# Zero rows written from sixteen partitions, layer 1's table look-up and bias scaling moved, and six unread products before layer 0's first slot

### What does this kernel compute?

```python
# layer 0
logits = h @ Wr + br; probs = softmax(logits); topv, topi = top_k(probs, 2)
y = relu(h @ W1[e] + b1[e]) @ W2[e] + b2[e]          # hidden width 512, for the two experts of a token
x = x + gb * sum(topv * y)
# layer 1
top_vals, top_idx = top_k(softmax(h @ gate_w + gate_b), 2)
y = (silu(h @ w1[e] + b1[e]) * (h @ w3[e] + b3[e])) @ w2[e] + b2[e]      # hidden width 176
z = silu(h @ sw1 + sb1) * (h @ sw3 + sb3) @ sw2 + sb2                  # shared, width 352
x = x + gb * (sum(top_vals * y) + z)
```

### Which lines change?

The zero rows come from a tile of 16 partitions by 8 rows instead of 128 partitions by one row: a write of 128 rows has 16 pieces of 4,160 bytes instead of 128 of 520 bytes. Slots behind the last used one all point at one block of 128 zero rows, for which the table's entries are capped, instead of at 15 blocks; so the two writes at the start shrink from 975 KB to 65 KB each. In layer 1 TensorE looks a slot's expert up between the hidden product of the slot before and the transpose, and VectorE scales the output biases between two stages of the shared product. TensorE computes six 128x128x512 products in float32 after the transpose of the bias rows; nobody reads them.

```diff
-    ROWS = DUMMY + SPARE * P
+    ROWS = DUMMY + P
...
-        zeros = sb("zeros", [P, RW])
+        ZR = 8
+        zeros = sb("zeros", [P // ZR, ZR * RW])
...
-                    eng.dma_start(xs[l][bass.ds(n[i] + (a + i) * REGION, P), :], zeros[:, :]).then_inc(z_sent, 16)
+                    eng.dma_start(xs[l][bass.ds(n[i] + (a + i) * REGION, P), :].rearrange("(p k) w -> p (k w)", k=ZR),
+                                  zeros[:, :]).then_inc(z_sent, 16)
...
-                sp.dma_start(xs[l][DUMMY:ROWS, :].rearrange("(k p) d -> p k d", p=P),
-                             zeros[:, :].unsqueeze(1).to_broadcast([P, SPARE, RW])).then_inc(z_sent, 16)
+                sp.dma_start(xs[l][DUMMY:ROWS, :].rearrange("(p k) w -> p (k w)", k=ZR), zeros[:, :]).then_inc(z_sent, 16)
...
-            pool.memset(zeros[:, D:D + 1].bitcast(I32), NOWHERE)
+            pool.memset(zeros[:, :].rearrange("p (k w) -> p k w", k=ZR)[:, :, D:D + 1].bitcast(I32), NOWHERE)
...
-                dve.tensor_copy(tbl[:, :], value_row).then_inc(t_ready, 1)
+                dve.tensor_scalar(tbl[:, :], value_row, float(DUMMY), None, ALU.min).then_inc(t_ready, 1)
...
             shared_add(0)
+            dve.wait_ge(ld_w1, 96 * E)
+            link(dve.tensor_tensor(b2B[:, :].rearrange("p (e d) -> p e d", e=E), b2B[:, :].rearrange("p (e d) -> p e d", e=E),
+                                   gB[:, 1, 1, :].unsqueeze(1).to_broadcast([P, E, D]), ALU.mult))
             shared_gate(2)
...
-            dve.wait_ge(ld_w1, 96 * E)
-            link(dve.tensor_tensor(b2B[:, :].rearrange("p (e d) -> p e d", e=E), b2B[:, :].rearrange("p (e d) -> p e d", e=E),
-                                   gB[:, 1, 1, :].unsqueeze(1).to_broadcast([P, E, D]), ALU.mult))
             run_slots(dve, SLOTS, NX, [(1, biased), (2, gated), (0, None), (5, result1)], experts)
...
             pe.transpose(bank[:, 3, 0:E * C0], b1r[:, :], ident[0:E * C0, 0:E * C0]).then_inc(s_mod, 1)
+            for _ in range(6):
+                pe.matmul(bank[:, 4, :], ident[:, :], W2s[:, 0:512], start=True, stop=True)
             pe.wait_ge(s_mod_ready, 5)
...
-            run_slots(pe, SLOTS, NX, [(1, slot_hidden1), (0, slot_turn(1)), (3, slot_turn_act),
-                                      (4, slot_out1), (0, None)], experts)
+            run_slots(pe, SLOTS, NX, [(1, slot_hidden1), (0, None), (0, slot_turn(1)), (3, slot_turn_act),
+                                      (4, slot_out1)], experts)
```

More of the change, by code:

```diff
@@ L98, in build @@
     REGION = T + P
-    SPARE = SLOTS - TOPK * T // P
     DUMMY = E * REGION
-    ROWS = DUMMY + SPARE * P
+    ROWS = DUMMY + P
     RW = D + 2
```

### What does the profiler show before the change?

The page is one execution under the profiler, slowest core; times in us unless marked ns, Lnnn a source line. Parts: engine busy times, 40 slices in busy tenths (PEclk is TensorE's granted clock), DMA queues, the critical chain, the costliest instruction groups (busy, mean ns, idle before and its releaser), DMA issues.

```text
span 535.3 us, 11091 instructions
## 1 busy us (share of the span) xinstructions
PE 424.1 (79%) x2525; PEld 312.1 (58%) x2525; DVE 364.5 (68%) x1229; ACT 266.8 (50%) x713; POOL 250.6 (47%) x322
## 2 busy tenths in 40 slices
PE   4889730979999937889988988985668979999950
PEld 3667610979999933456555655553524547777730
DVE  6879950446666643989999999999444445656636
ACT  3357610435555515678676767864332225656620
POOL 3105772235544542436455845755565003655560
PEclk9999955789999976999999999999589989999995
DMA  8951356455677928622306200000021111222107
GB/s 252 284 100 58 85 108 148 147 170 173 192 211 208 328 74 211 140 53 45 99 15 143 59 6 17 21 2 20 22 65 55 46 35 35 72 77 79 46 13 235
DMA packets 65904, 55.53 MB, mean 104 GB/s; under 512 B 9676, under 2 KB 55293, under 8 KB 65714
## 3 DMA queue, kind: packets, MB, share of 16 engines
q1 hardware_dynamic: 58914, 44.83, 32.3%
q0 software_dynamic: 5056, 8.48, 4.7%
q10 hardware_dynamic: 1872, 1.52, 1.3%
HBM read 41.15 MB, written 15.60 MB: 106 GB/s over the span
## 4 chain that ended last, share of the span: by engine, by line
PE 39%; DVE 33%; issue 12%; DMA 6%; POOL 3%; SPq 3%; ACT 2%; DVEq 0%; POOLq 0%; ACTq 0%
PE bank L1559 8%; PE bank L1552 6%; PE bank L1567 6%; PE bank L1645 5%; PE bank L1707 4%; DVE qk_sums L1248 4%; DVE work L1241 3%; DVE big L1241 3%; DVE work L1285 3%; POOL sorted_tokens L747 3%; PE bank L1599 2%; DVE ln_stats L261 2%; PE bank L1544 2%; PE bank L1699 2%; DMA big<-in_W 2%
## 5 line engine op out<-in xcount | busy, mean ns | idle before, releaser
L756 POOL DMA_INDIRECT results<-work x94 | 91.7, 976 | 129.1 <-DVE work L1215 62.5
L1599 PE MATMUL bank<-late,work 128*128 128x512 f32 x192 | 93.7, 616 | 2.6 <-ACT work L910 2.4
L888 ACT ACTIVATE work<-bank,mcol 128x128 f32<-128x128 f32 x94 | 43.0, 458 | 80.1 <-PE bank L1544 79.8
L1552 PE MATMUL bank<-work,big 128*128 128x128 f32 x376 | 52.5, 285 | 0.0
L1195 DVE TENSOR_SCALAR work<-bank,b_columns 128x128 f32<-128x128 f32 x94 | 28.7, 346 | 34.6 <-PE bank L1552 34.5
L1599 PEld LDWEIGHTS bank<-late,work 128*128 128x128 f32 x192 | 33.8, 195 | 30.9 <-issue 26.8
L1567 PE MATMUL bank<-big,work 128*128 x376 | 51.4, 281 | 0.1
L1552 PEld LDWEIGHTS bank<-work,big 128*128 128x128 f32 x376 | 48.3, 201 | 0.1
L1567 PEld LDWEIGHTS bank<-big,work 128*128 128x128 f32 x376 | 47.4, 198 | 0.3 <-issue 0.3
L1202 DVE TENSOR_TENSOR work<-bank,bias_big 128x352 f32<-128x352 f32 x47 | 24.6, 524 | 32.4 <-PE bank L1559 31.9
L747 POOL DMA_INDIRECT sorted_tokens<-late,router_at x32 | 31.2, 976 | 27.1 <-DVE late L1144 17.9
(11 more groups left out here) (227 smaller groups left out, 985.1 us busy)
## 6 DMA issues: line engine op xcount, KB each, us to landing
big<-in_W SPq DMA_DIRECT2D x47, 256.0 KB, 2.8
work<-sorted_tokens SPq DMA_DIRECT2D x94, 65.0 KB, 1.9
big<-in_w SPq DMA_DIRECT2D x48, 88.0 KB
big<-results SPq DMA_DIRECT2D x16, 256.0 KB, 3.3
sorted_tokens<-zeros SPq DMA_DIRECT2D x2, 975.0 KB, 17.6
sorted_tokens<-zeros SPq DMA_DIRECT2D x24, 65.0 KB, 2.5
late<-in_WqkvbT SPq DMA_DIRECT2D x1, 1544.0 KB
results<-work POOLq DMA_INDIRECT x94, 2.2
```

The lines of the kernel that those rows point to most:

```text
L756: pool.indirect_dma_start(ys[l], bass.IndirectOffsetOnAxis(xg[b][:, D:D + 1].bitcast(I32), 0), yo[b], None, bounds_check=TOPK * T - 1, oob ...
L888: act.activation(xgT[b % 2], bank[:, ends[b % 2], 0:P], ACT.Identity, bias=scale_shift[0], scale=scale_shift[1]).then_inc(e_xTc, 1)
L1552: last = pe.matmul(hidden_half(b, c), w1r[t % NW][:, c * P:(c + 1) * P], xgT[b % 2], start=True, stop=True)
L1599: last = pe.matmul(bank[:, 2 * k + i, :], h3T[b], Wqkvb[:, k * HD + i * 512:k * HD + (i + 1) * 512], start=True, stop=True)
```

### How long did it take before?

| | before |
|---|---|
| median of 3 runs | 538.92 us (538.51 to 539.86) |
| the profiled execution's own time | 537.07 us |
| its span | 535.3 us |
| TensorE busy | 424.1 us (79%) |
| VectorE busy | 364.5 us (68%) |
| ScalarE busy | 266.8 us (50%) |
| GpSimd busy | 250.6 us (47%) |
| DMA packets, bytes | 65904, 55.53 MB |

### What did the forecast say?

The prediction took the wait for the last scatter, before SyncE issues the slots' loads, as the limit to shorten. Only the zero rows counted: 538.9 - 2.3 = 536.6 us, range 534.0 to 539.4 us.

### What happened to the run time?

The kernel needs nearly the same time, 0.38% more.

The change made the kernel slower. Over 42 runs of each, the changed kernel took 540.65 us (536.8 to 543.4) and the kernel before 538.27 us (536.2 to 542.6). The ratio is 1.0038, with a 95% interval of 1.0023 to 1.0053, which is about 2 us.

The account below looks back on a forecast made before the run.

Parts of the forecast that it names:

- The step on the zero rows: Before layer 0's first slot: larger pieces clear the queue sooner, the last scatter lands earlier, SyncE's issues move up; 2.3 us gained.
- The wait by which I explained why a faster start brings nothing: Layer 0's slot 8 already waits 2.75 us for its expert weights; a faster start only lengthens this.
- The step on the bias scaling: Layer 1's start: moving the 2.28 us scaling gains 0 to 0.3 us, since ScalarE's copy releases TensorE's third hidden product.
- The step on the look-up: Layer 1's steady slots: look-up is outside the loop and should stay hidden behind the 0.85 us product after the move.
- My rival of 0.1 us in each of 47 slots: Layer 1: moved look-up delays each transpose; with 1 us of lower clock before slot 8, 542.3 us; chance of slower 0.13.
- The step on the products: Before layer 0's first slot: six products fill TensorE's wait, first slots run at full clock; brings nearly nothing.

### Why was the prediction wrong?

I forecast 536.6 us, a gain of 2.3 us from the zero rows and nothing from the rest. The changed kernel took 540.65 against 538.27 us, ratio 1.0038 (1.0023 to 1.0053), and the forecast range did not hold it.

Each part of the change was also run alone and in every combination, which gave ten traces with the kernels before and after: five with the zero rows in small pieces, five with large ones.

**The main cause: the gain of 2.3 us did not come, because SyncE's own issuing took the place of the wait for the scatter, and the moves in layer 1 cost time.** Each part can be read from four pairs of kernels that differ in it alone. By the means of these pairs, the moves cost 0.32% (about 1.7 us, give or take 0.9), the zero rows cost 0.23% (about 1.2 us, give or take 0.9) and the six products nothing that can be told from zero. With the two moves alone the kernel took 539.34 against 538.35 us (ratio 1.0025, 1.0006 to 1.0045); with everything but the moves it was at 1.0005 (0.9982 to 1.0028).

**The step on the zero rows failed at SyncE: its chain did not move up by 2.3 us.** I said that larger pieces would be gone sooner, that the last scatter of sorted rows would land 2 to 3 us sooner, at 87 to 88 us instead of 89.9, and that SyncE's whole issue chain would move up with it. The scatter did land sooner. From its start to its landing are 5.3 to 7.1 us in the five traces with small pieces (mean 6.4) and 4.7 to 4.9 us in the five with large ones (mean 4.8), a gain of 1.6 us. Two pairs of kernels that differ in the zero rows alone show it in the profile's own rows, by the count and the median time to landing of the scatters under way from 80 to 86 us. With the moves alone, then with moves and zero rows; with moves and products, then with the whole change:

```profile
sorted_tokens<-late,router_at POOLq DMA_INDIRECT x5, 6.0
...
sorted_tokens<-late,router_at POOLq DMA_INDIRECT x5, 4.9
...
sorted_tokens<-late,router_at POOLq DMA_INDIRECT x4, 7.2
...
sorted_tokens<-late,router_at POOLq DMA_INDIRECT x4, 4.9
```

But the zero rows themselves were not gone sooner. The views of the DMA queues from 74 to 94 us show it. The first row of each is ScalarE's queue with packets, MB and its share of 16 engines, and it carries eight of the sixteen zero writes; the second is the queue of GpSimd's scatters; the third is SyncE's zero writes with KB each and the median time to landing. Before:

```profile
q10 hardware_dynamic: 1152, 0.53, 20.0%
q0 software_dynamic: 320, 0.67, 13.7%
...
sorted_tokens<-zeros SPq DMA_DIRECT2D x8, 65.0 KB, 5.3
```

With the zero rows alone changed:

```profile
q10 hardware_dynamic: 256, 0.53, 25.6%
q0 software_dynamic: 312, 0.63, 10.1%
...
sorted_tokens<-zeros SPq DMA_DIRECT2D x8, 65.0 KB, 5.2
```

The zero rows' packets fall from 1152 to 256, the bytes stay, and neither the engines' time for them nor the landing shrinks. Their share was 18.3 to 25.6% in the five traces with small pieces and 25.5 to 26.5% in the five with large ones; that of the scatters fell from 13.7 to 16.8% to 9.7 to 10.8%. From the first issue of a zero write on SyncE to the landing of the last of the sixteen are 11.3 to 14.4 us with small pieces and 13.7 to 13.9 us with large ones.

What took the gain away is the issue. These are SyncE's issues of eight zero writes, four expert weights and the first slots' rows, before and after (start, duration of the stretch):

```profile
74.71 4.62 SPq L515 DMA_DIRECT2D sorted_tokens<-zeros  x8
80.11 2.91 SPq L610 DMA_DIRECT2D big<-in_W  x4
90.83 3.61 SPq L603 DMA_DIRECT2D work<-sorted_tokens  x5
...
76.01 10.26 SPq L515 DMA_DIRECT2D sorted_tokens<-zeros  x8
87.63 3.28 SPq L610 DMA_DIRECT2D big<-in_W  x4
91.89 3.63 SPq L603 DMA_DIRECT2D work<-sorted_tokens  x5
```

The eight zero writes took 4.2 to 4.7 us in all five traces with small pieces and 9.7 to 10.4 us in all five with large ones. The first two of the eight took 0.34 to 0.36 us each with either size; the growth is in the later ones, up to 2.20 us each, when writes were already under way.

**So one wait was exchanged for another.** Before, SyncE had issued everything and waited for the last scatter. After, the scatter had landed before SyncE was through with its issues, with no wait for it in any of the five traces. From the end of the last scatter instruction to SyncE's first slot load are 5.3 to 7.1 us with small pieces (mean 6.3) and 5.9 to 6.4 us with large ones (mean 6.2). That is the chain that I had moved up by 2.3 us.

The first slot's load also took longer, 2.4 to 3.1 us from its issue to the transpose instead of 1.9 to 2.1 us. The likely reason, which no run here tests, is the four expert loads, which now went out only 1.3 to 4.6 us ahead of it instead of 6.7 to 12.0 us. From the last scatter to the first slot are 7.5 to 9.1 us with small pieces (mean 8.3) and 8.7 to 9.5 us with large ones (mean 9.0). But this 0.6 us does not last. Slot 8 waits for its expert weights in all ten traces, and its transpose starts 25.6 to 28.2 us after the last scatter with small pieces (mean 27.1) and 26.2 to 27.1 us with large ones (mean 26.7). The wait by which I explained why a faster start brings nothing swallows a slower one too. So up to slot 8 the zero rows show neither the gain of 2.3 us nor a loss.

The Trainium skill ("Perfetto Trace Analysis", "DMA Instruction — HWDGE (DVE, Sync)") says that a DMA-issuing instruction's profiled time covers the wait for the descriptor generator and the generating itself. I would have expected from this that fewer pieces issue faster; the traces show two issues as fast as before and then slower ones, and which part of their time grew no run here tells.

The Trainium skill's "DMA: Bandwidth & Descriptors", in "Rules for kernel authors", advises joining many small transfers into a large one. No run here tests that, since each write kept its 65 KB and only its pieces grew. For the pieces, these rows show no gain in the write's own time.

**The step on the bias scaling was right about the old place and did not look at the new one.** I counted 0 to 0.3 us of gain at the start of layer 1's slots. There was none: from the first transpose to the last product layer 1's slots took 81.6 us with the moves alone and 81.7 us in the kernel before. In its new place the 2.29 us of VectorE delay the gates of the shared product, and TensorE's next hidden products wait for the first gate. From the table to the last residual addition are 16.54 us in five traces without the move and 16.85 us in five with it: a sure loss of 0.31 us. The look-up moved alone leaves the 16.54 us, so this is the scaling's.

**The step on the look-up was right for the steady slots and missed the first one.** I said that it is outside the loop, and the period stayed at 1.60 us. But it used to stand behind the transpose and now stands ahead of it, so the first slot's transpose stands behind a table read that nothing hides. From the last addition to this transpose are 0.05 us before and 0.51 us after, in every trace with the look-up moved: a sure loss of 0.46 us. My rival of 0.1 us in each of 47 slots was the wrong form of this cost.

**The step on the products was right in its result, though not in its reason.** I expected the first slots at the full clock and the gain lost in the wait of slot 8. The clock did rise from half to full at 84 us. But the last of them ended at 87.5 us, TensorE then idled for 6.8 us, and the stage from 92 to 96 us, with the first slot's transposes, was at half clock as before. Slot 8 still waited for its weights, until 112.66 us. Taking the products out of the changed kernel left it at 1.0069 (1.0043 to 1.0095), no faster than with them (1.0056, 1.0028 to 1.0084).

**What stays open.** The sure part of the moves is 0.31 + 0.46 = 0.77 us, or 0.14%, and the four pairs that differ in the moves gave 0.32%, with 0.17% either way. Whether the other 0.18% is real, for example because the longer wait ahead of layer 1's slots lets the clock fall there more often, is not shown: in ten traces that clock fell after seven such starts, in two of four kernels with neither move and in five of six with the look-up moved, which is too few. The zero rows' 0.23% has no place in the traces: nothing of it is left at slot 8, and in layer 1, where sixteen zero writes took SyncE 10.1 to 10.4 us instead of 8.8 us, the way from the table to the first slot is, in kernels alike in their moves, the same to 0.01 us with either size of pieces.

**Why the two profiles could not be read against each other.** Two executions of the very same changed kernel differ by more than the whole loss in single stages. In the profile of the changed kernel some of the first products of layer 1's slots ran at half clock, as they did in the profile of the kernel before. These are their stages from 440 to 445 us, before and after (length, busy PE, PEld, DVE, ACT and POOL, clock, DMA share, GB/s):

```profile
440.00:445.00 5.00, 4.78 (x18) 3.36 (x17) 1.54 (x4) 2.08 (x6) 0.00 (x0) 0.57 0.00 0
...
440.00:445.00 5.00, 4.14 (x10) 2.06 (x9) 1.54 (x4) 1.85 (x5) 0.00 (x0) 0.50 0.00 0
```

In the other execution of the changed kernel the clock stayed at full: from the first transpose to the last product layer 1's slots took 79.3 us, against 81.7 us in both profiles. That is 2.4 us, as much as the change cost, from whether a stretch at half clock fell there. In layer 0 the same two executions of the changed kernel differ the other way: from slot 8 to the last product they took 83.5 and 79.6 us. Only the pieces that repeat to 0.01 us, and many timed runs, could divide the loss.

### What carries over to other kernels?

Before a transfer is booked as cheaper in larger pieces, look at how long its queue is busy for the same bytes and at how long each issue holds the issuing engine: an engine that issues everything in one row can become the wait that the transfer was. A gain or a loss ahead of a later wait counts only if what ends that wait moves too. When an operation is moved out of a busy place, cost it in the new one (what waits for the engine there), and for a stage that is moved inside a pipelined loop check the first turn too, where nothing hides it. Where the executions of a kernel spread by 1%, in part through the clock, a change of 0.4% is divided by stretches that repeat exactly and by runs of all combinations of its parts, and not by one profile beside another.

### What did the runs show of the hardware that was not expected?

Writing 65 KB as 16 pieces of 4,160 bytes from 16 partitions held SyncE's queue for up to 2.20 us an issue, and eight of them for 9.7 to 10.4 us, though the first two took 0.34 to 0.36 us each; as 128 pieces of 520 bytes from 128 partitions the eight took 4.2 to 4.7 us. The size of the pieces and the number of partitions changed together, and no run parts the two. The DMA engines' share for the writes did not fall with an eighth of the pieces. GpSimd's scatters beside them landed sooner, the last one 4.7 to 4.9 us after its start instead of 5.3 to 7.1 us.

TensorE's clock, raised to full by 7.3 us of products, was back at half in the stage that began 4.5 us after their end.

A table read on TensorE's queue cost nothing that showed in the steady slots (1.60 us a slot on either side of the move), and 0.46 us ahead of the first transpose, where no product ran beside it.
